# Moving one weight sum to VectorE and the output stores and x loads to SyncE's queue

## The edit

VectorE makes the fourth sum of each block's first group, late in the down product of the block before, with a semaphore of its own. The stores of a block are requested by SyncE ahead of the loads of group 2 of the next block, and the load of x for the block after behind the loads of that group. At the end of the kernel SyncE requests the last block's stores. The first block's weights are asked for four groups ahead in place of three, and the load of the output bias and the first residual additions come later by two and one groups.

```diff
-LEAD = 3
+LEAD = 4
...
+    n_s4 = lambda k, g: (NG - 1) * (k - 2) + g
...
     def wait_x(eng, k):
...
-        elif k >= 2:
-            eng.wait_ge(s_x[k % 2], 16 * (k // 2))
+        elif k == 2:
+            eng.wait_ge(s_x2, 16)
+        elif k >= 3:
+            eng.wait_ge(s_x[k % 2], 16 * ((k - 1) // 2))
...
     # TensorE, group(k, g)
-            eng.wait_ge(s_s4, G - NG + 1)
+            if g == 0:
+                eng.wait_ge(s_s4v, k - 1)
+            else:
+                eng.wait_ge(s_s4, n_s4(k, g))
...
     # VectorE
+        def fourth_sum(k):
+            G = grp(k, 0)
+            eng.wait_ge(s_ws[G % 2], n_w(G))
+            eng.wait_ge(s_wb[G % 2], n_w(G))
+            eng.tensor_sub(slot(G, S4), slot(G, A12), slot(G, S2)).then_inc(s_s4v, 1)
...
     # VectorE, down(k), after the addition pu[m] of the last products
+                if k < NT and m == 0:
+                    fourth_sum(k + 1)
...
                 first_down()
+                fourth_sum(2)
...
     # SyncE
+        def store(k, m):
+            p = k % 2
+            r0 = (k - 1) * T + m * 128
+            eng.wait_ge(s_comb, n_b(k, 2 * m + 1))
+            eng.dma_start(out_h[r0:r0 + 128, :],
+                          xbuf[p][:, m * D:(m + 1) * D]).then_inc(s_out[p], 16)
+
+        def load_x(k):
+
+            eng.wait_ge(s_out[k % 2], 64 * ((k - 1) // 2))
+            eng.dma_start(x_dst(k), x_src(k)).then_inc(s_x[k % 2], 16)
...
             if g == 1 and k >= 3:
                 stream_last(k - 1)
+            if g == 2:
+                for b in bord(k - 1):
+                    if b % 2:
+                        store(k - 1, b // 2)
...
             eng.dma_start(slot(G, A12, 2), wgu_t[rows, SLOT:3 * SLOT]).then_inc(s_wb[q], 16)
+            if g == 2 and k < NT:
+                load_x(k + 1)
         stream_down(NT)
         stream_last(NT)
...
         eng.dma_start(out_h[rows, 0:512], xbuf[p][:, D:D + 512]).then_inc(s_fin, 16)
+        for m in (2, 3, 0):
+            store(NT, m)
...
     # GpSimd
-            if k == 1:
-                fourth_sum(grp(2, 0))
-            elif k < NT:
-                fourth_sum(grp(k + 1, 0))
             for i, b in enumerate(bord(k)):
-                m, n = b // 2, b % 2
                 combine(k, b)
-                if n == 1 and not (k == NT and m == 1):
-                    eng.dma_start(
-                        out_h[(k - 1) * T + m * 128:(k - 1) * T + m * 128 + 128, :],
-                        xbuf[p][:, m * D:(m + 1) * D]).then_inc(s_out[p], 16)
                 if k == 1 and i < 4:
                     residual(2, i)
-            if k + 2 <= NT:
-                eng.wait_ge(s_out[p], 64 * ((k + 1) // 2))
-                eng.dma_start(x_dst(k + 2), x_src(k + 2)).then_inc(s_x[p], 16)
```

More of the change, by code:

```diff
@@ L163, in build_nc @@
     s_xw = sem("s_xw")
+    s_x2 = sem("s_x2")
     s_x = [sem("s_x_even"), sem("s_x_odd")]
@@ L175, in build_nc @@
     s_p, s_d, s_a, s_l = sem("s_p"), sem("s_d"), sem("s_a"), sem("s_l")
-    s_sd, s_sp, s_s4, s_xt, s_t = sem("s_sd"), sem("s_sp"), sem("s_s4"), sem("s_xt"), sem("s_t")
+    s_sd, s_sp, s_s4, s_s4v, s_xt, s_t = sem("s_sd"), sem("s_sp"), sem("s_s4"), sem("s_s4v"), sem("s_xt"), sem("s_t")
     s_out = [sem("s_out_even"), sem("s_out_odd")]
@@ L995, in sync_prog @@
                 eng.wait_ge(s_p, n_p(G - 2, P7))
-                eng.wait_ge(s_s4, G - 2 - NG + 1)
+                if g == 2:
+                    eng.wait_ge(s_s4v, k - 1)
+                else:
+                    eng.wait_ge(s_s4, n_s4(k, g - 2))
             eng.dma_start(slot(G, S2, 3), sums_h[rows, :]).then_inc(s_ws[q], 16)
@@ L1010, in sync_prog @@
         eng.wait_ge(s_fin, 32)
+        eng.wait_ge(s_out[0], 64 * (NT // 2) - 16)
+        eng.wait_ge(s_out[1], 64 * (NT // 2))
     def gpsimd_prog(eng):
@@ L1076, in gpsimd_prog @@
                               xe[0:WARM, :].rearrange("(j p) c -> p j c", p=128)).then_inc(s_xw, 16)
+            if g == 3:
                 eng.dma_start(boutb[:, :], bout_h[0:1, :].to_broadcast([128, D])).then_inc(s_bout, 16)
@@ L1079, in gpsimd_prog @@
                 eng.dma_start(winT[:, :], win_t[:, :]).then_inc(s_win, 16)
-            if 4 <= g < 8:
-                if g == 4:
+            if 5 <= g < 9:
+                if g == 5:
                     eng.wait_ge(s_bout, 16)
-                residual(1, g - 4)
+                residual(1, g - 5)
             if g == G_WTR:
                 eng.wait_ge(s_tr, n_tr(0, 1))
-                eng.dma_start(x_dst(2), x_src(2)).then_inc(s_x[0], 16)
+                eng.dma_start(x_dst(2), x_src(2)).then_inc(s_x2, 16)
                 eng.dma_start(woutT[:, :], wout_t[:, :]).then_inc(s_wout, 16)
@@ L1091, in gpsimd_prog @@
         for k in range(1, NT + 1):
-            p = k % 2
             if k >= 2:
@@ L1095, in gpsimd_prog @@
                     hidden(k, g)
-            if k == 1:
-                fourth_sum(grp(2, 0))
-            elif k < NT:
-                fourth_sum(grp(k + 1, 0))
             for i, b in enumerate(bord(k)):
-                m, n = b // 2, b % 2
                 combine(k, b)
-                if n == 1 and not (k == NT and m == 1):
-                    eng.dma_start(
-                        out_h[(k - 1) * T + m * 128:(k - 1) * T + m * 128 + 128, :],
-                        xbuf[p][:, m * D:(m + 1) * D]).then_inc(s_out[p], 16)
                 if k == 1 and i < 4:
                     residual(2, i)
-            if k + 2 <= NT:
-                eng.wait_ge(s_out[p], 64 * ((k + 1) // 2))
-                eng.dma_start(x_dst(k + 2), x_src(k + 2)).then_inc(s_x[p], 16)
-        eng.wait_ge(s_out[0], 64 * (NT // 2) - 16)
-        eng.wait_ge(s_out[1], 64 * (NT // 2))
     with nc.Block() as block:
```

## What the kernel has to compute

```python
xn = layernorm(x)
u  = einsum('bld,ed->ble', xn, W_in) + b_in
h  = scan over l of  h = exp(lambda_log) * h + gamma * u
s  = einsum('bld,ed->ble', h, W_out) + b_out + xn
f  = (silu(xn @ wg.T) * (xn @ wu.T)) @ wd.T      # wg, wu, wd = int weights / 127
out = x + s * silu(f)
```

## Baseline

| what | value |
|---|---|
| median time of three runs | 1258.47 us |
| the profiled execution, its own time | 1253.86 us |
| its span, the slowest core (core 1) | 1252.3 us |
| spans of the eight cores | 1225.9 to 1252.3 us |
| busy: TensorE / VectorE / ScalarE / GpSimd | 1151.7 / 751.8 / 359.3 / 590.0 us |
| granted TensorE clock, mean of core 1 | 0.974 |
| bytes moved by DMA, core 1 | 241.38 MB, mean 193 GB/s |

### One profiled run, no edit

The page is one execution under the profiler, slowest core; times in us unless marked ns, Lnnn a source line. Parts: engine busy times, 40 slices in busy tenths (PEclk is TensorE's granted clock), DMA queues, the critical chain, the costliest instruction groups (busy, mean ns, idle before and its releaser), DMA issues.

```text
span 1252.3 us, 22732 instructions; the slowest of 8 cores (1225.9 to 1252.3 us)
## 1 busy us (share of the span) xinstructions
PE 1151.7 (92%) x7592; PEld 747.3 (60%) x7592; DVE 751.8 (60%) x995; ACT 359.3 (29%) x675; POOL 590.0 (47%) x536
## 2 busy tenths in 40 slices
PE   4989999899978999899997999879997999979995
PEld 2444445786447854678446874468644885458842
DVE  3444866777565666656675666646665567556632
ACT  3143123232222332233232323323132233223301
POOL 2351175662545615556065642556334661546606
PEclk9999999999989999899999999989999999989998
DMA  6999913983459745697438964478444883549713
GB/s 223 238 287 262 308 36 110 282 227 125 138 167 279 241 131 168 166 290 240 118 135 252 253 203 135 134 231 268 159 135 142 289 259 116 147 157 257 238 47 117
DMA packets 83906, 241.38 MB, mean 193 GB/s; under 512 B 36048, under 2 KB 36048, under 8 KB 78544
## 3 DMA queue, kind: packets, MB, share of 16 engines
q1 hardware_dynamic: 71472, 187.72, 51.2%
q0 software_dynamic: 9728, 42.73, 11.2%
q10 hardware_dynamic: 2592, 9.48, 1.9%
HBM read 210.81 MB, written 26.21 MB: 189 GB/s over the span
## 4 chain that ended last, share of the span: by engine, by line
PE 51%; POOLq 13%; DMA 12%; issue 10%; POOL 5%; SPq 3%; ACT 2%; DVE 2%; DVEq 1%; ACTq 0%
PE pb L344 33%; PE pb L386 9%; POOLq L1067 6%; POOLq L1070 6%; DMA wbuf<-wgu_t 6%; PE pb L324 5%; SPq L944 3%; POOL wbuf L1040 2%; PE pb L423 2%; DMA wdfull<-wgu_t 2%; DMA wbuf<-sums 2%; PE pb L297 2%; POOL out L1104 1%; DMA xbuf<-xe 1%; POOL xnb L1020 1%
## 5 line engine op out<-in xcount | busy, mean ns | idle before, releaser
L344 PE MATMUL pb<-tsum,wbuf 128*128 128x256 f16 x2688 | 332.0, 278 | 34.3 <-DVE c L824 28.4
L344 PEld LDWEIGHTS pb<-tsum,wbuf 128*128 128x128 f16 x2688 | 267.1, 100 | 73.9 <-issue 37.6
L1040 POOL TENSOR_TENSOR wbuf<-wbuf 128x1024 f16<-128x1024 f16 x84 | 180.2, 2145 | 259.0 <-DMA wbuf<-wgu_t 225.3
L344 PE MATMUL pb<-xnbT,wbuf 128*128 128x256 f16 x2016 | 256.7, 277 | 27.4 <-DVE u L824 14.5
L344 PEld LDWEIGHTS pb<-xnbT,wbuf 128*128 128x128 f16 x2016 | 198.4, 99 | 59.6 <-issue 32.7
L541 ACT ACTIVATE silu<-c 128x256 bf16<-128x256 f32 x252 | 104.5, 415 | 191.1 <-DVE c L824 189.1
L824 DVE SCALAR_TENSOR_TENSOR c<-pb,pu 128x512 f32<-128x512 f32 x168 | 115.7, 691 | 37.7 <-PE pb L344 36.5
L1068 POOL TENSOR_TENSOR xbuf<-xbuf,c 128x512 f32<-128x512 f32 x64 | 82.6, 1290 | 88.0 <-issue 83.5
L686 DVE TENSOR_TENSOR_SCAN guT<-lam_sb,carry,guT 128x512 bf16<-128x512 f32 x64 | 104.8, 1676 | 27.4 <-ACT guT L516 26.7
L824 DVE SCALAR_TENSOR_TENSOR pu<-pb,pu 128x512 f32<-128x512 f32 x84 | 58.0, 691 | 101.9 <-ACT pu L547 75.0
L1048 POOL TENSOR_TENSOR hbT<-c,silu 128x256 f16<-128x256 f32 x84 | 56.3, 671 | 125.3 <-ACT silu L541 125.2
(11 more groups left out here) (94 smaller groups left out, 1121.2 us busy)
## 6 DMA issues: line engine op xcount, KB each, us to landing
wbuf<-sums SPq DMA_DIRECT2D x84, 768.0 KB, 6.5
wbuf<-wgu_t SPq DMA_DIRECT2D x84, 512.0 KB, 6.3
wbuf<-wd_t SPq DMA_DIRECT2D x21, 1536.0 KB, 6.6
wbuf<-wgu_t SPq DMA_DIRECT2D x84, 256.0 KB, 6.3
out<-xbuf POOLq DMA_DIRECT2D x31, 512.0 KB, 3.8
xbuf<-xe POOLq DMA_DIRECT2D x7, 2048.0 KB, 17.5
wdfull<-wgu_t SPq DMA_DIRECT2D x12, 1024.0 KB, 15.8
sums<-wbuf ACTq DMA_DIRECT2D x12, 768.0 KB, 11.2
```

What stands on the lines that cost most here:

```text
L344: ins = eng.matmul(bank[:, half * 256:half * 256 + 256], w[:, half * 512 + kc * 128:half * 512 + kc * 128 + 128], rhs(kc), start=(first an ...
L1040: eng.tensor_sub(slot(G, S4), slot(G, A12), slot(G, S2)).then_inc(s_s4, 1)
```

## Timing with the edit

The kernel now needs 4.3% less time.

The kernel after the change takes 1203.87 us, the median of four runs (1202.65 to 1311.19); the kernel before took 1257.51 us in the same comparison. The ratio is 0.957, with a 95% interval of 0.954 to 0.960. The time lies 17 us under the forecast of 1221 us, and just under its range.

The account below looks back on a forecast made before the run. TensorE, busy 92% of the span, was taken as the bound, with gains only in its waits between blocks and at the end. 27 + 6 + 6 = 39 us, less about 2, gave 1258.5 - 37 = 1221 us, range 1205 to 1240.

Parts of the forecast that it names:

- 27 us for these waits: First group of a block: TensorE's 28.4 us of waits for VectorE's third addition nearly vanish; counted as 27 us.
- 6 us for TensorE's waits for the fourth weight sums made by GpSimd: GpSimd no longer waits for stores to land before x's load, removing most of 7.0 us; counted as 6 us.
- 6 us for the end of the kernel: Kernel's end: without requests the last combining, at 1249.9 us, ends about 7 us sooner; counted as 6 us.
- GpSimd would be done some 13 us sooner: Block's end: without requests and the first fourth sum, GpSimd's combining ends some 13 us sooner, before VectorE's scans end.
- the gap between multiplication and addition without a request: GpSimd's combining: idle gap read as 0.22 us without a store request, against 4.25 us behind one request.
- the wait for VectorE's second addition, 14.5 us in all, stays: Where one block passes into the next: TensorE's wait for this addition was to remain at 14.5 us, no gain counted.
- The rival: SyncE's queue: x's 2 MB hold weights back 11 us in six loads, 66 us lost, about 1287 us; slower: 0.04.
- about 2 us for later waits: Taken off the summed gain of 39 us, leaving 37 us, for waits that come later.
- first block, which the forecast counted as nothing: First block: asking for its weights earlier was counted as no gain.

## Review

### Why the forecast had the mechanism right and the size wrong

**The main cause.** The kernel is faster because GpSimd no longer asks for the output's stores between the slabs that it combines at a block's end. With the stores alone moved to SyncE, the kernel took 0.954 (0.947 to 0.961) of its time before, as much as the whole change with 0.957 (0.954 to 0.960) on another chip, and TensorE's waits for the addition on VectorE that needs the last slab (the third addition of a block's first group) fell from 18.5 to 32.8 us on the eight cores to 0.2 to 0.8. GpSimd's idle time in front of its additions to x was 88.0 us before the change and is 9.9 us after it (core 1).

**What was right.** The forecast of 1221 us (1205 to 1240) counted 27 us for these waits, 6 us for TensorE's waits for the fourth weight sums made by GpSimd, and 6 us for the end of the kernel. Measured on core 1: 27.6, 6.5 and 6.7 us. It said that GpSimd would be done some 13 us sooner; in the fourth block it was 14.5 (22.6 us after the start of the input projection before, 8.0 after), in blocks three to eight 14 to 18. One reading was wrong and changed nothing: the gap between multiplication and addition without a request is 0.14 us; the 0.22 us stand ahead of the multiplication.

**The step that failed: the sum took waits off at constant matmul time.** The forecast added up waits (27 + 6 + 6 us, less 2) and nothing else. It left out that the granted clock falls when TensorE pauses. Before the change, in the 7 us behind two pauses of 2.1 and 2.0 us, the clock was 0.61 and 40 matmuls ran; at 1.00, 81 ran in 8.6 us. With the pauses gone, the same matmuls took 11.8 us less on core 1, and the mean clock rose from 0.974 to 0.990. This term alone is two thirds of the 17 us between forecast and result. That the pauses bring the clock down rests on the traces: the stretches at the lower clock on core 1, up to its last matmul, stand behind pauses, before the change each behind one of 2.0 to 7.0 us, while pauses of 2.39 and 2.53 us left the clock up. With the stores alone moved, core 5's TensorE was busy for 1131.8 us against 1148.6. That it is the pauses, and not something that comes with them, no run separates.

**A second step that failed: "the wait for VectorE's second addition, 14.5 us in all, stays".** This is the addition ahead of the third one in the same group. The wait fell to 7.6 us, and in blocks three to eight from 9.2 us to none. In the traces VectorE is late there when GpSimd's slabs run beside its scans and the small cast behind them. All instances of that cast, shortest, median and longest in ns, before and after:

```profile
L700 DVE CAST carry<-guT x8: 172/884/1208, 138.7 to 1107.4; 128x8 f32<-128x8 bf16 x8
```

```profile
L708 DVE CAST carry<-guT x8: 170/172/172, 134.8 to 1071.3; 128x8 f32<-128x8 bf16 x8
```

In the fourth block the cast took 1.21 us before and ended within 0.1 us of GpSimd's multiplication of a slab; the last scan ended 17.1 us after the projection's start before and 16.2 after, so scans and cast together gave back 1.9 us, and the wait had been 2.1. After, GpSimd has nothing to do then. With the stores alone moved, GpSimd still worked beside the scans, their median was 1.86 us (core 4) against 1.28, and 10.7 to 12.0 us of this wait stayed on cores 4 to 7 (before: 13.3 to 16.7); with the fourth sum moved too and x's load left on GpSimd the median was 1.28 again (core 5) and 6.0 to 10.1 us stayed. So about half of this gain came with the stores, and most of the rest with the sum's move on top of them (the first block's earlier weights were moved in that run too). The Trainium skill says in "SBUF — State Buffer", section "Who interferes with whom", that a VectorE instruction with two SBUF inputs contends with a GpSimd instruction that reads SBUF; the scans are such instructions, and their times agree.

**Parts that do not add up.** The fourth sum alone moved to VectorE gave 0.978 (0.970 to 0.986), more than the 2 to 3 us of the sum itself: on GpSimd it also held the slabs back until its weights had landed, and without it the fourth block's last slab came 17.7 us after the projection's start on core 4, 8.2 us sooner than before. With the stores alone moved it came after 15.2 us. VectorE's second addition ended 19.5 us after that start on this core before the change (20.3 on core 1); a slab done by then costs nothing, so either part alone took away nearly all of the wait for the third addition (0.2 and 1.7 us were left on core 4). On cores 4 to 7 of one chip the stores alone gave 60.7 us and the sum alone 31.6.

**The rival was real and small.** The forecast named x's 2 MB ahead of the weights in SyncE's queue, at 66 us if nothing absorbed it, and allowed about 2 us for later waits. TensorE's waits for weights in the groups rose by 13.1 us (from 7.1 to 20.2). With x's load given back to GpSimd the kernel took 0.944 of the time before on cores 4 to 7, the change itself 0.954 on those of another chip: some 12 us lost, most of what the clock and the second addition had given beyond the forecast. So the forecast came as near as it did partly by luck: gains that it had not counted, 24 us on core 1, stood against a cost of 13 us for which it had allowed 2.

**The whole, core 1, in us:** third addition -27.6, fourth sums -6.5, end -6.7, matmul time -11.8, second addition -6.9, VectorE's gate multiplication -3.5, first block, which the forecast counted as nothing, -2.2 (weights -5.9, start +3.7), the down product's wait -0.4, weights +13.1: -52.5, where the span fell by 51.2.

**Why the stores are cheap where they are now.** Two kernels left the requests on GpSimd but behind all slabs. With x's load in its old place, the waits for the third addition were 0.2 to 0.5 us, but GpSimd waited for the stores to land (10.9 us in one block) and TensorE 29 to 52 us for the fourth sums, and the kernel took 1242.9 us on cores 4 to 7, against 1254.8 before. With x's load later, the waits for the fourth sums were 3.1 to 7.6 us, but those for weights 27.9 us on the slowest core, and the kernel took 0.995 (0.991 to 0.999). A request behind the slabs thus delays the slabs and the sums little; what the second kernel lost, it lost to late weights, while the stores and x's load travelled beside them; how much of that is the stores', no run separates. After the change the stores are asked for between 480.6 and 487.3 us of the trace, when the weights for both buffers have been asked for and SyncE's next request for weights is 6.5 us away.

### What to carry to other kernels

When a wait of TensorE is taken away, count with it the slow matmuls that follow it: read the granted clock of the stretch behind each pause, not of the whole span. Ask of a DMA request not only which engine makes it but what stands behind it on that engine (a drain, a wait for landing) and whether its bytes meet a stretch in which the queue is empty. Two remedies for one late engine do not add up: compare its end with the moment at which the next engine needs it.

### What the hardware showed that was not expected

- Behind a 512 KB store asked for by GpSimd, one multiplication and a drain of the engine, the next addition came after 1.4 to 7.0 us of idle time (core 1), where it came after 0.14 us without a request. Of four such stores asked for together the last landed 10.9 and 14.6 us after its request. SyncE's stores landed in a median of 4.0 us with the stores alone moved and of 7.8 us with the whole change, so the landing time alone does not tell the two engines' requests apart. That GpSimd's own work on a request is what takes the time was not measured.
- A cast of 128x8 on VectorE took up to 1.21 us while GpSimd worked, and 0.17 us alone; scans of 512 columns went from a median of 1.28 us to 1.76 to 2.06 us (eight cores) when GpSimd's slabs ran beside them without gaps.
- Behind nine groups of pauses on core 1 before the change, each with one of 2.0 to 7.0 us, TensorE's granted clock read its lower level; two pauses of 2.4 and 2.5 us left it up. With 34.0 us of TensorE's waits, 11.8 us of matmul time went.
